# Scan decay factors from SBUF in the first and last tiles, and the output mix spread over tiles 51 to 62

**Trace summary.** The page is one execution under the profiler, slowest core; times in us unless marked ns, Lnnn a source line. Parts: engine busy times, 40 slices in busy tenths (PEclk is TensorE's granted clock), DMA queues, the critical chain, the costliest instruction groups (busy, mean ns, idle before and its releaser), DMA issues.

```text
span 5148.3 us, 70454 instructions
## 1 busy us (share of the span) xinstructions
PE 4343.1 (84%) x20739; PEld 1932.9 (38%) x20739; DVE 3924.9 (76%) x6749; ACT 2201.1 (43%) x2939; POOL 2323.7 (45%) x1526
## 2 busy tenths in 40 slices
PE   6878998788978888788987889879898788988986
PEld 2316342263413534144341633316333163422633
DVE  6797768877598776977669776797767977688774
ACT  1452355424454244532545325452354423554243
POOL 1593117831286312952139522494116931178312
PEclk8879898798978899788997889879898788987998
DMA  6350424414243222423134231441414404244042
GB/s 210 132 179 36 77 70 155 166 40 77 72 159 138 65 52 96 168 105 79 39 120 172 77 79 44 143 168 51 91 64 139 172 36 75 70 154 170 30 87 70
DMA packets 189136, 531.26 MB, mean 103 GB/s; under 512 B 23772, under 2 KB 68160, under 8 KB 181248
## 3 DMA queue, kind: packets, MB, share of 16 engines
q1 hardware_dynamic: 180312, 502.16, 31.9%
q0 software_dynamic: 8368, 23.73, 1.4%
HBM read 457.92 MB, written 67.11 MB: 102 GB/s over the span
## 4 chain that ended last, share of the span: by engine, by line
PE 43%; DVE 22%; issue 18%; POOL 8%; ACT 4%; DVEq 3%; DMA 1%; SPq 1%; POOLq 0%; ACTq 0%
POOL buf_scan L819 6%; DVE part_max L2032 5%; PE ps L1449 5%; DVE buf_scan L1903 5%; PE ps L1540 5%; PE ps L1261 4%; PE ps L1481 3%; PE ps L1522 3%; PE ps L1387 3%; PE ps L1213 2%; PE ps L1407 2%; DVE buf_du L1927 2%; PE ps L1235 2%; PE ps L1326 2%; PE ps L1281 2%
## 5 line engine op out<-in xcount | busy, mean ns | idle before, releaser
L819 POOL TENSOR_TENSOR buf_scan<-buf_scan,buf_decay 128x1024 f32<-128x1024 f32 x512 | 1195.3, 2355 | 153.4 <-DVE buf_scan L1903 153.4
L2032 DVE TENSOR_REDUCE part_max<-ps 128x1 f32<-128x512 f32 (+3 forms) x1216 | 730.0, 656 | 193.9 <-PE ps L1484 119.7
L1026 ACT ACTIVATE ps<-buf_delta,neg_a 128x1024 f32<-128x1024 f32 x512 | 572.5, 1118 | 679.6 <-DVE buf_scan L1903 676.1
L1117 ACT ACTIVATE buf_decay<-ps 128x1024 f32<-128x1024 f32 (+2 forms) x640 | 593.8, 938 | 593.8 <-PE ps L1522 591.0
L1301 PE MATMUL ps<-buf_scan,ident 64*64 64x512 f32 x4096 | 761.1, 827 | 36.0 <-POOL buf_scan L819 35.0
L864 POOL TENSOR_SCALAR_AFFINE_SELECT buf_decay<-buf_decay 128x256 f32<-128x256 f32 (+1 forms) x384 | 190.0, 498 | 1139.1 <-ACT buf_decay L1117 1137.8
L1291 PE MATMUL ps<-w_v,pick_state 96*128 96x512 bf16 x1024 | 419.6, 502 | 322.8 <-DVE xT L1884 170.7
L1903 DVE TENSOR_TENSOR_SCAN buf_scan<-ps,xT 128x1024 f32<-128x1024 f32 x256 | 581.2, 2280 | 25.1 <-ACT ps L1026 25.1
L1903 DVE TENSOR_TENSOR_SCAN buf_scan<-ps,xn 128x1024 f32<-128x1024 f32 x256 | 581.8, 2280 | 16.6 <-ACT ps L1026 16.2
L1291 PEld LDWEIGHTS ps<-w_v,pick_state 96*128 96x128 bf16 x1024 | 68.8, 105 | 920.0 <-DVE xn L1884 370.1
L1540 PE MATMUL ps<-buf_decay,buf_du 128*32 128x512 f32 (+3 forms) x3072 | 327.8, 499 | 11.2 <-POOL buf_decay L864 10.7
(11 more groups left out here) (264 smaller groups left out, 7322.2 us busy)
## 6 DMA issues: line engine op xcount, KB each, us to landing
buf_decay<-c_rows_dram SPq DMA_DIRECT2D x512, 512.0 KB, 3.9
buf_u<-qk_parts SPq DMA_DIRECT2D x192, 128.0 KB, 5.2
buf_decay<-sorted_h_dram SPq DMA_DIRECT2D x27, 640.0 KB, 5.8
sorted_out_dram<-buf_scan SPq DMA_DIRECT2D x27, 640.0 KB, 3.3
w_stream<-in_w_moe SPq DMA_DIRECT2D x8, 2048.0 KB, 10.0
w_stream<-w_sorted SPq DMA_DIRECT2D x8, 2048.0 KB, 7.7
buf_y<-in_c_trig SPq DMA_DIRECT2D x8, 2048.0 KB, 9.0
buf_delta<-w_sorted SPq DMA_DIRECT2D x9, 1792.0 KB, 8.8
```

Source lines behind the costliest of these rows:

```text
L819: nc.gpsimd.tensor_tensor(scan[:, k % RING, :], scan[:, k % RING, :], c_rows[:, k % RING, :], ALU.mult).then_inc(read_out.sem, 1)
L1026: nc.scalar.activation(decay[decay_slot(k)], delta[:, c, :], ACT.Exp, scale=neg_a[:, n, c:c + 1]).then_inc(decay_ready.sem, 1)
L1117: nc.scalar.activation(probs_view(n % PROBS, cols, heads), heads_view(2 + 2 * (n % SLOTS), cols, heads), ACT.Exp, scale=float(DH) ** -0.5) ...
L2032: nc.vector.tensor_reduce(part_max[:, i, s0 // HALF, heads[0]:heads[-1] + 1], raw_view(bank, cols, heads), AX_X, ALU.max)\
```

**Timings so far.**

- median of 3 runs: 5142.61 us (5138.75 to 5145.97)
- profiled execution: 5150.18 us, its span 5148.3 us
- PE busy: 4343.1 us (84%)
- DVE busy: 3924.9 us (76%)
- POOL busy: 2323.7 us (45%)
- ACT busy: 2201.1 us (43%)
- first batch row, 220 to 300 us, of 80.00 us: DVE 79.38, POOL 75.73, PE 63.18
- same row, 300 to 380 us, of 80.00 us: DVE 79.95, POOL 76.29, PE 59.65
- scan tiles of the first batch row: first scan starts at 173.80 us, last ends at 383.07 us
- eight SBUF to SBUF products on DVE (L1779): 693.60 to 697.24 us
- two selections on POOL (L864) within them: 693.98 to 695.62 us

**Task.**

```python
delta = jax.nn.softplus(jnp.einsum('ble,fe->blf', u, dt_w) + dt_b)
Bt = jnp.einsum('ble,ne->bln', u, Bp_w) + Bp_b
Ct = jnp.einsum('ble,ne->bln', u, Cp_w) + Cp_b
def step(h, inp):
    d_, b_, c_, u_ = inp
    dA = jnp.exp(d_[..., None] * A)
    h = dA * h + (d_ * u_)[..., None] * b_[:, None, :]
    y = jnp.einsum('ben,bn->be', h, c_)
    return (h, y)
y = ys.transpose(1, 0, 2) + u * Dskip
return jnp.einsum('ble,de->bld', y, out_w) + out_b
```

**Patch.** Odd tiles up to tile 17 put their decay factors into chunk 3 of `buf_du` in SBUF, and tiles 50 to 63 into chunks 0 and 1 of `buf_du`, which are free then. Tiles 19 to 49 use the two PSUM slots as before. The B rows of tiles 1 and 3 go to banks 4 and 5, the projections of chunks 2 and 3 start at tiles 3 and 12 instead of 1 and 6, and the drive of tile 2 is made before the scan of tile 1. The mix of chunks 0 to 2 uses banks 2 to 5 and is issued in twelve pieces of two output tiles each, within tiles 51 to 62.

```diff
--- before.py
+++ after.py
@@ -133,14 +133,20 @@
 POOL_DRIVES = made_before(TILES_IN_SCAN, True)
 STEPS = NE * NT // 2
 DT_BANKS = (2, 6, 4, 4)
-SINGLE = 13
+IN_PSUM = 19
+AT_END = 50
+IN_SECOND = (1, 3)
+KEEP_SECOND = 10
+ROWS_OVER = {0: None, 1: None, 2: 0, 3: 1, 4: 2}
 SOFTEN = (5, 6, 7, 8)
 FINISH = (10, 12)
 
 
 def decay_slot(k):
 
-    return 0 if k < SINGLE else k % 2
+    if k >= AT_END:
+        return 3 + k % 2
+    return 2 if k < IN_PSUM and k % 2 else k % 2
 
 
 def turn_plan(g):
@@ -391,13 +397,17 @@
                 return probs[:, slot, :, 0:cols]
             return probs[:, slot, :, :].rearrange("p r (h s) -> p (r h) s", h=2)[:, :, 0:cols]
 
-        b_bank = ps[:, 0:2, :].rearrange("p r s -> p (r s)")
-        decay = [ps[:, 2 + 2 * r:4 + 2 * r, :].rearrange("p r s -> p (r s)") for r in range(2)]
+        b_banks = [ps[:, r:r + 2, :].rearrange("p r s -> p (r s)") for r in (0, 4)]
+        decay = [ps[:, 2 + 2 * r:4 + 2 * r, :].rearrange("p r s -> p (r s)") for r in range(2)] + [du[:, r, :] for r in (EC - 1, 0, 1)]
         y_bank = ps[:, 6:8, :].rearrange("p r s -> p (r s)")
 
         def tile_bank(i):
 
             return ps[:, i // 2, (i % 2) * D:(i % 2 + 1) * D]
+
+        def mix_bank(i):
+
+            return ps[:, 2 + i // 2, (i % 2) * D:(i % 2 + 1) * D]
 
         def tap(j):
 
@@ -1018,11 +1028,11 @@
                     if n == 0:
                         act.wait_ge(delta_ready.sem, delta_ready.at(b, c + 1))
                         alone(act)
-                    if k == SINGLE:
+                    if k == IN_PSUM:
                         act.wait_ge(dt_pre.sem, dt_pre.at(b, NH * 3))
                         alone(act)
-                    if k > 0:
-                        act.wait_ge(scan_ready.sem, scan_ready.at(b, k if k < SINGLE else k - 1))
+                    if k > 1:
+                        act.wait_ge(scan_ready.sem, scan_ready.at(b, k - 1))
                     nc.scalar.activation(decay[decay_slot(k)], delta[:, c, :], ACT.Exp,
                                          scale=neg_a[:, n, c:c + 1]).then_inc(decay_ready.sem, 1)
 
@@ -1031,7 +1041,7 @@
                     at = made_before(k, True)
                     act.wait_ge(b_rows_mm.sem, b_rows_mm.at(b, k + 1))
                     act.wait_ge(drive_pooled.sem, drive_pooled.at(b, at - 1))
-                    nc.scalar.activation(b_rows[:, at % 2, :], b_bank, ACT.Copy).then_inc(b_copied.sem, 1)
+                    nc.scalar.activation(b_rows[:, at % 2, :], b_banks[k in IN_SECOND], ACT.Copy).then_inc(b_copied.sem, 1)
 
                 decay_of(0)
                 keep_step(1)
@@ -1042,14 +1052,14 @@
                     nc.scalar.activation(y[:, c, :], y_bank, ACT.Copy).then_inc(y_out.sem, 1)
 
                 for k, (c, n) in enumerate(SCAN_TILES):
-                    if k == SINGLE // 2 - 1:
-                        keep_step(2)
-                    if k + LEAD == SINGLE:
-                        keep_step(3)
                     if k + LEAD + 1 < TILES_IN_SCAN and BY_POOL[k + LEAD + 1]:
                         copy_b(k + LEAD + 1)
                     if k + LEAD < TILES_IN_SCAN:
                         decay_of(k + LEAD)
+                    if k == KEEP_SECOND:
+                        keep_step(2)
+                    if k == IN_PSUM - LEAD - 1:
+                        keep_step(3)
                     if c > 0 and n == 1:
                         complete_y(c - 1)
                     if c + 1 < EC and n in SOFTEN:
@@ -1285,10 +1295,11 @@
 
                 def state_rows(k):
 
-                    if k > 0:
-                        wait_b_used(pe, b, k - 1)
+                    over = ROWS_OVER.get(k, k - 1)
+                    if over is not None:
+                        wait_b_used(pe, b, over)
                     for half in range(NH):
-                        last = mm(ps[:, half, :], pick_state[:, SCAN_TILES[k][1], :],
+                        last = mm(ps[:, 4 * (k in IN_SECOND) + half, :], pick_state[:, SCAN_TILES[k][1], :],
                                   bc_parts[:, half * HALF:(half + 1) * HALF], start=True, stop=True)
                     last.then_inc(b_rows_mm.sem, 1)
 
@@ -1317,13 +1328,13 @@
                 def mix_bias(pairs):
 
                     for p in pairs:
-                        mm(ps[:, p, :], ones_bf[:, :],
+                        mm(ps[:, 2 + p, :], ones_bf[:, :],
                            bias[:, 2 * NE, :].unsqueeze(1).to_broadcast([BIAS_ROWS, 2, D]), start=True, stop=False)
 
                 def mix(e, tiles):
 
                     for i in tiles:
-                        last = mm(tile_bank(i), y[:, e, i * P:(i + 1) * P],
+                        last = mm(mix_bank(i), y[:, e, i * P:(i + 1) * P],
                                   (out_w if i < NT // NH else out_w_turned)[:, e, :], start=False,
                                   stop=(e == EC - 1 and i % 2 == 1))
                         if e == EC - 1 and i % 2:
@@ -1335,8 +1346,8 @@
                 pe.wait_ge(bc_split.sem, bc_split.at(b, 1))
                 alone(pe)
                 state_rows(0)
+                state_rows(1)
                 project_step(1, 1)
-                state_rows(1)
                 state_rows(2)
                 pe.wait_ge(dt_pre.sem, dt_pre.at(b, NH))
                 alone(pe)
@@ -1345,25 +1356,25 @@
                         state_rows(k + LEAD + 1)
                     if k > 1:
                         add_share(k - 2)
-                    for c, first in ((2, 1), (3, SINGLE // 2)):
+                    for c, first in ((2, 3), (3, KEEP_SECOND + 2)):
                         if first <= k < first + 4:
                             part = k - first
+                            if part == 0 and c == 2:
+                                wait_b_used(pe, b, IN_SECOND[-1])
+                                alone(pe)
                             if part == 0 and c == 3:
                                 pe.wait_ge(dt_pre.sem, dt_pre.at(b, NH * 2))
                                 alone(pe)
                             project_step(c, part // 2, range(2 * (part % 2), 2 * (part % 2) + 2))
-                    if k == TILES_IN_SCAN - 2:
-                        wait_b_used(pe, b, TILES_IN_SCAN - 1)
+                    if k == AT_END + 1:
                         pe.wait_ge(y_out.sem, y_out.at(b, EC - 1))
+                        pe.wait_ge(scan_ready.sem, scan_ready.at(b, AT_END))
                         alone(pe)
-                        mix_bias(range(2))
-                        for e in range(EC - 1):
-                            mix(e, range(NT // 2))
-                        pe.wait_ge(scan_ready.sem, scan_ready.at(b, TILES_IN_SCAN - 1))
-                        alone(pe)
-                        mix_bias(range(2, 4))
-                        for e in range(EC - 1):
-                            mix(e, range(NT // 2, NT))
+                    if AT_END < k <= AT_END + (EC - 1) * NT // 2:
+                        pair, e = divmod(k - AT_END - 1, EC - 1)
+                        if e == 0:
+                            mix_bias((pair,))
+                        mix(e, (2 * pair, 2 * pair + 1))
                 add_share(TILES_IN_SCAN - 2)
                 add_share(TILES_IN_SCAN - 1)
 
@@ -1881,13 +1892,12 @@
                         alone(dve)
                     dve.wait_ge(b_rows_mm.sem, b_rows_mm.at(b, k + 1))
                     dve.wait_ge(scan_ready.sem, scan_ready.at(b, k + 1 - RING))
-                    tt(drive[k % RING], du[:, SCAN_TILES[k][0], :], b_bank, ALU.mult).then_inc(drive_made.sem, 1)
+                    tt(drive[k % RING], du[:, SCAN_TILES[k][0], :], b_banks[k in IN_SECOND], ALU.mult).then_inc(drive_made.sem, 1)
 
                 make_drive(0)
                 for k, (c, n) in enumerate(SCAN_TILES):
                     if k == 1:
                         make_drive(1)
-                    if k == 2:
                         make_drive(2)
                     if k > 1 and k + LEAD < TILES_IN_SCAN and not BY_POOL[k + LEAD]:
                         make_drive(k + LEAD)
@@ -1906,7 +1916,7 @@
                 def add_product(made):
                     def add(p):
                         dve.wait_ge(made.sem, made.at(b, p + 1))
-                        tt(all_h[:, p * HALF:(p + 1) * HALF], all_h[:, p * HALF:(p + 1) * HALF], ps[:, p, :], ALU.add)
+                        tt(all_h[:, p * HALF:(p + 1) * HALF], all_h[:, p * HALF:(p + 1) * HALF], ps[:, 2 + p, :], ALU.add)
                     return add
 
                 layer_norm(b, 1, add_product(mix_mm))
```

**Estimate beforehand.** DVE was taken to set the scan's pace, with POOL close behind. Per row 25 + 11 − 6 = 30 us lost, 240 us over eight rows, less a little for POOL's queue: 5370 us, range 5250 to 5430 us.

**After the run.** Change in run time: +4.1%.

The changed kernel takes 5356.62 us (median of 4 runs, 5349.11 to 5358.33) against 5143.24 us of the kernel before beside it. The ratio is 1.0413, with a 95% interval of 1.0395 to 1.0431: 213 us slower. It lies in the range of the prediction and 13 us from its point.

The account below looks back on a forecast made before the run.

Parts of the forecast that it names:

- the exclusion: In the scan, a DVE instruction with two SBUF inputs and a POOL instruction reading SBUF take turns; 240 us lost over eight rows.
- the strongest other one: Scans from SBUF run undisturbed beside POOL: 8 × 15 us gained, 5022 us; faster by over 0.2% was given 16%.
- The sign of it in the kernel before: A DVE product with two SBUF inputs took 416 ns as a rule, up to 854 ns, with POOL selections inside one series.
- The tail, 25 us lost per batch row: Tiles 50 to 63: 14 scans and some 16 POOL instructions in turn, 69 us against DVE's 44 us.
- The first tiles, 11 us lost per row: Tiles 0 to 18: nine scans and 24 POOL instructions make 76 us against about 65 us, swallowing the gains at the start.
- The end, 6 us gained per row: Last scan to reading of y: 10.15 us before; with the mix spread out, a 2.36 us product and about 1.5 us of additions remain.
- the deduction: POOL's queue may take up a little of the 240 us lost over eight rows; the point was 5370 us.

**Why the prediction was right.**

**What made the kernel slower.** The prediction said that it would be slower, because a scan on VectorE with both inputs in SBUF and a GpSimd instruction that reads SBUF exclude each other. That is the main cause of what was measured, 5356.62 us against 5143.24 us: the two ran one after the other, and tiles 50 to 63 alone, all with decay in SBUF, lost 187 us. The change puts the decay of 23 of 64 tiles per batch row into SBUF, where the drive lies already, and GpSimd multiplies by the C rows at the same time. These 184 scans of a run take 3.4 to 3.6 us on average instead of 2.28 us, and GpSimd's product 2.91 us instead of 2.355 us, since the record holds the waiting as well. With the decay of tiles 50 to 63 in SBUF and nothing else changed, the kernel took 5341 us against 5148 us. With GpSimd's instructions of this stage cut to 32 of 1024 columns, all scans took 2.28 us again and the change was 91 us faster than the kernel before with the same cut, instead of 213 us slower. By that difference the exclusion costs about 300 us. This is an estimate and somewhat high: the cut also shortens the one product that must follow the last scan, by 2.1 us per row or 17 us. The way that the prediction held to be the strongest other one, scans undisturbed and 15 us gained per row, is what this cut comes near to; it gave 11 us per row.

**The sign of it in the kernel before.** The prediction took the exclusion from a product of two SBUF operands that took 416 ns as a rule and up to 854 ns with GpSimd selections nearby. The trace says more than the prediction used: 16 of these 64 products took about 0.85 us, and each of the 16 began while a GpSimd selection was running. None of the 48 others did, and none of them took over 0.43 us. It was still evidence of another instruction, and it carried over to a scan of 2.28 us. The Trainium skill ("SBUF — State Buffer", section "SBUF: two separate sides") says that a VectorE instruction with two SBUF inputs and a GpSimd instruction that reads SBUF hold the shared ports in turn, each for the whole instruction. The traces agree: a scan recorded from 376.97 to 380.24 us ended 2.20 us after the GpSimd instruction in front of it, and the next one of GpSimd ended 2.14 us after the scan. That is some 0.2 us less than its 2.36 us, so for this instruction "the whole" is slightly too much by the measurement. The traces also agree on what is free of it: VectorE's drive, with one input in PSUM, kept its 1.19 us beside a running GpSimd instruction. No run separates GpSimd's reads of SBUF from its writes: each of its instructions here does both.

**The tail, 25 us lost per batch row: 23.3 us.** The prediction had 69 us for tiles 50 to 63 against 44 us. They took 64.1 us against 40.8 us. The 44 us counted 11 drives of VectorE at 1.2 us where nine started within the tail. The 69 us added 14 scans of 2.2 us and 16 GpSimd instructions of 2.36 us; at 2.15 us for each of the 30, half of the 4.3 us in which a scan and a GpSimd instruction followed each other, they make 64.5 us. So both terms were too high, by 3 and 5 us. The mechanism is the one predicted; that the errors nearly cancelled in the difference is luck.

**The first tiles, 11 us lost per row: 4.6 us.** This term was mis-sized. Tiles 0 to 18 were put at 76 us and took 74.8 us, but the comparison was wrong: the same tiles took 72.2 us before in the first row, not 65 us. So this stretch lost 2.9 us per row, and the tiles up to 49, which read their decay from PSUM as before, another 1.7 us. In the first row only five of the nine scans from SBUF were held up, by 7.2 us in all; others slipped in, and GpSimd did the waiting. It then came late with the `du` of the next chunk, for which VectorE waited 4.8 us. The second decay slot and the second B bank did work: the 5.2 us of waiting for decay per row disappeared, and with GpSimd cut short these tiles went from 71.8 to 65.5 us. So the exclusion took 9 us per row back.

**The end, 6 us gained per row: 4.1 us.** The prediction left one product and 1.5 us of additions behind the last scan. From the last scan to the reading of y it took 6.4 us on average, against 10.5 us before. The mix is off this path, but the product of tile 62 had been held behind the last scan, so the rest of that product, 2.1 us in the first row, comes on top. With GpSimd cut short 2.2 us remained.

**What the sum had not.** From y to the next row's first scan the changed kernel takes 2.3 us more per row. In the first row it is 1.0 us by 467.70 us, within the first experts, 2.3 us by 516.77 us and 3.4 us at the next scan; in windows inside the first two of these stretches TensorE was granted, on average, less of its clock: 0.93 of full speed (2.4 GHz) where the kernel before had 1.00, and 0.97 where it had 1.00. The windows of the changed kernel (after the length, PE busy; the granted clock third from the end):

```profile
436.50:462.00 25.50, 25.50 (x137) 21.13 (x136) 19.36 (x75) 9.79 (x20) 3.76 (x3) 0.93 0.00 1
...
488.00:516.00 28.00, 25.87 (x124) 20.70 (x123) 24.52 (x88) 8.99 (x24) 15.88 (x14) 0.97 0.00 1
```

and of the kernel before, the last one in its fifth row and at the place of the first:

```profile
411.00:436.00 25.00, 24.97 (x141) 20.89 (x140) 20.06 (x76) 9.79 (x20) 3.81 (x4) 1.00 0.00 1
...
462.00:488.00 26.00, 23.86 (x117) 19.12 (x116) 23.83 (x85) 8.70 (x23) 14.12 (x12) 1.00 0.00 1
...
2893.68:2919.18 25.50, 25.50 (x137) 21.20 (x136) 19.42 (x74) 9.79 (x20) 3.75 (x3) 0.93 0.00 1
```

The first row does not stand for all. In batch rows 4 to 7 the kernel before was granted 0.93 and 0.96 in these two places as well. From the reading of y to the next scan it took 401.3 us on average in rows 1 to 3 and 404.1 us in rows 4 to 7, and the changed kernel 405.2 us in all seven. So some 12 of the 16.4 us lie in the three rows in which the kernel before had the full clock there; that the clock is the reason is argued, not shown.

What lowers the clock stays open. TensorE had been busy for 15.28 of the 16.00 us from 378 to 394 us before, with the mix in one piece, and for 9.06 of 17.50 us from 402 to 419.5 us after; but the stretch was 9 us longer per run with the decay moved alone too, where the mix was still in one piece, and 14.4 us longer in the changed kernel than in the one before when both had GpSimd's work cut, where tiles 50 to 63 took their old 40.8 us and the first of the two places was granted 0.93 in both kernels. So neither the spread mix nor the slow last tiles are needed to make this stretch longer, and the clock in the first place is not the whole of it.

Per row the terms came to 25 + 11 - 6 = 30 us and measured 23.3 + 4.6 - 4.1 + 2.3 = 26 us. Eight rows at 30 us would be 240 us, or 5383 us; the prediction went down to 5370 us for what GpSimd's queue might take up, for which it had no row. That the point was only 13 us too high is owed to the tail, where mechanism and size held, and otherwise to luck: a loss put too large in the first tiles, a gain put too large at the end, a loss behind it that the sum did not have, and the deduction.

**What to carry to other kernels.**

Before moving an operand of a VectorE instruction from PSUM to SBUF, look at what the other input is and whether GpSimd reads SBUF in the same stretch. Here scan and product took 2.28 and 2.355 us side by side while one scan input was in PSUM, and 4.3 us for the two in turn once both were in SBUF, and that outweighed all the waits that the move removed. In these traces an instruction whose recorded duration grew or spread while its shape stayed the same was waiting, and a GpSimd recorded as busy for 64.18 of 64.18 us was blocked for about two fifths of them: the same instructions filled 38.24 us before. So compare the shortest and the longest duration of one shape before trusting a share of busy time.

**What the runs showed that I had not expected.**

- The two did not alternate with their full durations added: 2.20 us from one scan to the next instruction of VectorE and 2.36 us for the product make 4.56 us, and the two in turn took 4.3 us. The GpSimd instruction ended 2.14 us after the scan that it had waited for, so about 0.2 us of it ran under the scan.
- How much a scan from SBUF suffers depends on the moment: the same form took 2.26 us to 4.43 us in one run, and in the first tiles of the first row four of nine went undisturbed, with the cost on GpSimd's side.
- In the kernel before, cutting GpSimd's instructions of this stage to 32 columns changed the time by less than 0.2% (0.9993, 0.9982 to 1.0005). Work that was free there set the pace once the scans had to take turns with it.
